# Causal blocks of the transposed scores: masked on GpSimd after the exponential instead of by TensorE matmuls before it

**Profiler page.** The page is one execution under the profiler, slowest core; times in us unless marked ns, Lnnn a source line. Parts: engine busy times, 40 slices in busy tenths (PEclk is TensorE's granted clock), DMA queues, the critical chain, the costliest instruction groups (busy, mean ns, idle before and its releaser), DMA issues.

```text
span 480.0 us, 9697 instructions
## 1 busy us (share of the span) xinstructions
PE 391.8 (82%) x3752; PEld 208.2 (43%) x3752; DVE 317.3 (66%) x647; ACT 243.7 (51%) x321; POOL 199.9 (42%) x172
## 2 busy tenths in 40 slices
PE   2803378799999989999999999999999997988750
PEld 1401144355555554545454545454545453543320
DVE  0202186366958995899589958985799589875316
ACT  0500111465566566656665666566656564665641
POOL 8520013315442439243925292529261924053150
PEclk9965595799999999999999999999999997997785
DMA  6579959498638853986297729871888174010002
GB/s 181 139 97 187 197 108 180 128 180 160 117 111 189 158 124 112 212 144 159 94 223 150 160 85 218 158 166 61 231 151 180 44 163 67 4 45 4 1 1 88
DMA packets 33550, 62.13 MB, mean 129 GB/s; under 512 B 4800, under 2 KB 11616, under 8 KB 33504
## 3 DMA queue, kind: packets, MB, share of 16 engines
q1 hardware_dynamic: 31808, 57.05, 55.7%
q0 software_dynamic: 1008, 3.67, 2.2%
q10 hardware_dynamic: 688, 0.79, 0.5%
HBM read 39.19 MB, written 20.99 MB: 125 GB/s over the span
## 4 chain that ended last, share of the span: by engine, by line
PE 42%; DVE 25%; issue 10%; DMA 9%; ACT 5%; POOL 4%; SPq 4%; DVEq 0%; POOLq 0%; ACTq 0%
PE ps_side L782 10%; PE ps_o L866 9%; DVE block_max L641 9%; PE ps_s L818 8%; PE ps_t L843 7%; SPq L294 3%; ACT probs L517 3%; DVE mean L702 3%; DMA scratch_K<-parts_k 2%; DVE squares L700 2%; DMA ctxT_sb<-in_ctxT 2%; PE ps_t L849 2%; PE ps_s L824 2%; PE ps_side L775 2%; PE ps_side L797 2%
## 5 line engine op out<-in xcount | busy, mean ns | idle before, releaser
L641 DVE TENSOR_REDUCE block_max<-ps_s 128x8 f32<-128x1024 f32 x160 | 193.1, 1219 | 99.9 <-PE ps_s L824 99.0
L517 ACT ACTIVATE probs<-ps_t 128x1024 f32<-128x1024 f32 x160 | 163.8, 1023 | 111.1 <-PE ps_t L849 110.9
L818 PE MATMUL ps_s<-stack_K,stack_Q 53*128 53x384 f32 (+3 forms) x512 | 83.1, 384 | 24.5 <-issue 14.2
L843 PE MATMUL ps_t<-stack_Q,stack_K 55*128 55x384 f32 (+3 forms) x512 | 81.4, 376 | 15.5 <-ACT probs L517 11.8
L866 PE MATMUL ps_o<-probs,v_op 128*32 128x512 f32 (+3 forms) x1024 | 93.1, 460 | 0.1
L818 PEld LDWEIGHTS ps_s<-stack_K,stack_Q 53*128 53x128 f32 x512 | 42.3, 192 | 89.8 <-issue 54.4
L466 POOL TENSOR_TENSOR acc<-acc,base 128x256 f32<-128x256 f32 x32 | 23.2, 726 | 93.5 <-DVE acc L684 92.0
L428 POOL TENSOR_TENSOR parts_k<-proj_k,parts_k 128x512 fp32r<-128x512 f32 x14 | 17.9, 1279 | 90.8 <-ACT parts_k L541 90.7
L843 PEld LDWEIGHTS ps_t<-stack_Q,stack_K 55*128 55x128 f32 x512 | 42.8, 195 | 27.5 <-ACT probs L517 22.8
L782 PE MATMUL ps_side<-ctxT_sb,wk_sb 128*128 128x512 f32 x60 | 34.5, 704 | 23.3 <-DMA ctxT_sb<-in_ctxT 13.8
L849 PE MATMUL ps_t<-triangle,select 64*128 64x128 bf16 (+1 forms) x640 | 43.9, 216 | 0.0
(11 more groups left out here) (99 smaller groups left out, 439.0 us busy)
## 6 DMA issues: line engine op xcount, KB each, us to landing
stack_K<-scratch_K SPq DMA_DIRECT2D x96, 128.0 KB, 4.5
stack_Q<-scratch_Q SPq DMA_DIRECT2D x96, 128.0 KB, 4.5
scratch_K<-parts_k SPq DMA_DIRECT2D x16, 512.0 KB, 4.0
scratch_Q<-parts_q SPq DMA_DIRECT2D x16, 512.0 KB, 5.9
ctxT_sb<-in_ctxT SPq DMA_DIRECT2D x8, 512.0 KB, 4.6
x_sb<-in_x SPq DMA_DIRECT2D x8, 512.0 KB, 7.2
xT_sb<-in_xT SPq DMA_DIRECT2D x7, 512.0 KB, 6.7
out<-y POOLq DMA_DIRECT2D x7, 512.0 KB, 3.4
```

The source lines that it names most:

```text
L517: nc.scalar.activation(probs[:, slot:slot + 2, :], ps_t[:], ACT.Exp, scale=SCALE).then_inc(p_ready, 1)
L641: v.tensor_reduce(dst, ps_s[n % 2][:].rearrange("p b (c k) -> p (b c) k", k=P), AX.X, ALU.max)\
L818: mm(banks[:, s, c:c + w], q_s[rows, pair, tile * P:(tile + 1) * P], k_s[rows, pair, 0:w], start=(k == 0), stop=False, skip_group_check=True)
L843: mm(ps_t[:, s, c:c + w], k_s[rows, pair, tile * P:(tile + 1) * P], q_s[rows, pair, S - w:S], start=(k == 0), stop=False, skip_group_check ...
```

**Starting point.**

| what | value |
|---|---|
| time, median of 3 | 480.65 us |
| profiled execution: its own time / its span | 481.74 us / 480.0 us |
| busy share of the span: PE, DVE, ACT, POOL | 82%, 66%, 51%, 42% |
| busy from 265 to 310 us (45 us): PE, DVE, ACT, POOL | 42.35, 35.64, 28.41, 24.52 us |
| granted TensorE clock from 130 to 400 us | 1.00 of full speed |
| triangle matmuls 64x128 on `ps_t` from 150 to 400 us | 252 |
| waits from 200 to 400 us: `probs` for `ps_t` / VectorE for `ps_s` / TensorE weights for the row maxima | 53.4 / 30.9 / 15.1 us |

**Reference program.**

```python
Q = jax.nn.relu(queries @ Wq.T + bq)
K = jax.nn.relu(keys @ Wk.T + bk)
V = jax.nn.relu(values @ Wv.T + bv)          # keys and values are both ctx
Qh, Kh, Vh = split_heads(Q), split_heads(K), split_heads(V)
scores = einsum('bhqd,bhkd->bhqk', Qh, Kh) / sqrt(16)
scores = where(key_mask == 0, NEG, scores)   # keys whose channels sum to 0
scores = where(causal == 0, NEG, scores)     # row q sees keys k <= q
attn = softmax(scores) * query_mask
out = einsum('bhqk,bhkd->bhqd', attn, Vh) + queries
out = gamma * (out - mean) / (std(ddof=1) + 1e-8) + beta
```

**Change tried.** The triangle matmuls of the transposed side go. After each exponential GpSimd sets to zero, by two `affine_select` on one or two 128x128 blocks each, the probabilities of keys that lie after the query. The products wait for the selects and stand one step later in TensorE's order, the copy of their result likewise, and the transpose of output group 2 goes from step 13 to 14. GpSimd's order is now written step by step: the mask first, then one piece of the other work; the addend is computed in two halves, the last scaling by row tiles of 128, and the value sum goes to step 16.

```diff
-PV_AFTER = {2: 0, 4: 1, 0: 2}
+PV_AFTER = {3: 0, 0: 1, 1: 2}
...
+            def causal(b, j):
+                n = b * STEPS + j
+                columns = [c for _, _, c, _ in key_pieces(j)]
+                first, step = columns[0] // P, (columns[-1] - columns[0]) // P or 1
+                slot = 2 * (j % GROUP_STEPS)
+                pool.wait_ge(p_ready, n + 1)
+                for s in range(2):
+                    blocks = probs[:, slot + s, :].rearrange("p (k c) -> p k c", c=P)
+                    blocks = blocks[:, first:columns[-1] // P + 1:step, :]
+                    g.affine_select(out=blocks, in_=blocks, compare_op=ALU.is_ge, fill=0.0, base=0,
+                                    pattern=[[0, len(columns)], [1, P]], channel_multiplier=-1).then_inc(p_masked, 1)
...
-            def addend(b):
+            def addend(b, part):
...
+                steps.done(g.tensor_tensor(base[:, tiles, :], v_sum[b % 2][:].unsqueeze(1).to_broadcast([P, 2, D]),
+                                           uniform[:, tiles].unsqueeze(2).to_broadcast([P, 2, D]), ALU.mult))
+                g.tensor_tensor(base[:, tiles, :], base[:, tiles, :], x_sb[b % 2][:, tiles, :], ALU.add)\
+                    .then_inc(base_ready, 1)
...
-            def leave(b):
+            def leave(b, q):
...
+                steps.done(g.tensor_tensor(y[:, q, :], y[:, q, :], gamma_sb[:], ALU.mult))
+                g.tensor_tensor(y[:, q, :], y[:, q, :], beta_sb[:], ALU.add).then_inc(y_scaled, 1)
...
+                for m in range(STEPS):
+                    at, j = transposed(t, m)
+                    if at is not None:
+                        causal(at, j)
+                    if b < B and m == 4:
+                        low("K", b, 0)
+                    if t >= 1 and m == 6:
+                        addend(t - 1, 0)
+                    if t >= 1 and m == 7:
+                        addend(t - 1, 1)
+                    if b < B and m == 8:
+                        low("Q", b, 0)
+                    if t >= 1 and m in (9, 11, 15, 19):
+                        if m == 19:
+                            residual(t - 1, 3)
+                        else:
+                            residual(t - 1, (m - 9) // 2 if m < 15 else 2)
+                    if t >= 2 and m in (10, 12, 13, 14):
+                        leave(t - 2, (10, 12, 13, 14).index(m))
+                    if b < B and m == 16:
+                        value_sum(b)
+                    if b < B and m == 17:
+                        low("K", b, 1)
+                    if b < B and m == 18:
+                        values(b)
+                    if b < B and m == 19:
+                        low("Q", b, 1)
...
-                columns = [c for _, _, c, _ in pieces]
-                for e in range(2):
-                    for s in range(2):
-                        rows = slice(s * SUB, (s + 1) * SUB)
-                        last = mm(diagonals(ps_t[:, s, :], columns, e), select[rows, e, :],
-                                  triangle[rows, 1, :].unsqueeze(1).to_broadcast([SUB, len(columns), SUB]),
-                                  start=False, stop=(e == 1), skip_group_check=True)
...
-                pe.wait_ge(p_ready, b * STEPS + group * GROUP_STEPS + (2, 4, 5)[step])
+                pe.wait_ge(p_masked, 2 * (b * STEPS + group * GROUP_STEPS + (2, 4, 5)[step]))
```

More of the change, by code:

```diff
@@ L50 @@
 SIDE = {0: ("VS", 0), 1: ("M", 1), 2: ("K", 0), 4: ("O", 0), 5: ("Q", 0), 7: ("V", 0), 8: ("V", 1), 9: ("O", 1),
-        10: ("V", 2), 11: ("M", 0), 12: ("V", 3), 13: ("O", 2), 14: ("KM", 0), 15: ("K", 1), 17: ("Q", 1), 19: ("O", 3)}
+        10: ("V", 2), 11: ("M", 0), 12: ("V", 3), 14: ("O", 2), 13: ("KM", 0), 15: ("K", 1), 17: ("Q", 1), 19: ("O", 3)}
 HIGH = {3: ("K", 0), 6: ("Q", 0), 16: ("K", 1), 18: ("Q", 1)}
@@ L210, in xattn @@
         p_ready = sem("p_ready")
+        p_masked = sem("p_masked")
         pv_done = sem("pv_done")
@@ L279, in load_x @@
                 if b >= 2:
-                    sp.wait_ge(base_ready, b - 1)
+                    sp.wait_ge(base_ready, 2 * (b - 1))
                     sp.wait_ge(query_ready, b - 1)
@@ L450, in values @@
                               ).then_inc(v_op_ready, 1)
-            def addend(b):
[L454 to L460, removed]
+            def addend(b, part):
+                tiles = slice(2 * part, 2 * part + 2)
+                if part == 0:
+                    pool.wait_ge(factor_ready, b * GROUPS + 1)
+                    steps.done(g.tensor_scalar(uniform[:], factor[0][:, :, 0], 0.5 / TINY, 1.0 / S, ALU.is_ge, ALU.mult))
+                    pool.wait_ge(read["VS"], nth("VS", b))
+                    pool.wait_ge(x_in, (b + 1) * 16)
+                steps.done(g.tensor_tensor(base[:, tiles, :], v_sum[b % 2][:].unsqueeze(1).to_broadcast([P, 2, D]),
+                                           uniform[:, tiles].unsqueeze(2).to_broadcast([P, 2, D]), ALU.mult))
+                g.tensor_tensor(base[:, tiles, :], base[:, tiles, :], x_sb[b % 2][:, tiles, :], ALU.add)\
+                    .then_inc(base_ready, 1)
             def residual(b, i):
@@ L464, in residual @@
                 pool.wait_ge(read["O"], nth("O", b, i))
-                pool.wait_ge(base_ready, b + 1)
+                pool.wait_ge(base_ready, 2 * (b + 1))
                 g.tensor_tensor(acc[b % 2][:, :, cols], acc[b % 2][:, :, cols], base[:, :, cols], ALU.add)\
                     .then_inc(resid_ready, 1)
-            def leave(b):
[L470 to L476, removed]
+            def leave(b, q):
+                pool.wait_ge(y_ready, b * NT + q + 1)
+                if q == 0:
+                    pool.wait_ge(w_in["G"], N_W)
+                steps.done(g.tensor_tensor(y[:, q, :], y[:, q, :], gamma_sb[:], ALU.mult))
+                g.tensor_tensor(y[:, q, :], y[:, q, :], beta_sb[:], ALU.add).then_inc(y_scaled, 1)
+                if q == NT - 1:
+                    pool.wait_ge(y_scaled, (b + 1) * NT)
+                    pool.dma_start(out[b].rearrange("(n p) d -> p n d", p=P), y[:]).then_inc(out_done, 16)
             low("Q", 0, 0)
@@ L558, in evacuate @@
                     if b >= 2:
-                        act.wait_ge(base_ready, b - 1)
+                        act.wait_ge(base_ready, 2 * (b - 1))
                     nc.scalar.activation(v_sum[b % 2][:], ps_side[:, 0:D], ACT.Copy).then_inc(read[kind], 1)
@@ L585, in _ @@
                         exponentials(b, j)
-                        if j % GROUP_STEPS == 0 and j > 0:
+                        if j % GROUP_STEPS == 1 and j > 1:
                             copy_output(b, j // GROUP_STEPS - 1)
-                    if j == 0 and t >= 1:
+                    if j == 1 and t >= 1:
                         copy_output(t - 1, GROUPS - 1)
@@ L675, in output_group @@
                 if i == 0 and b >= 1:
-                    dve.wait_ge(base_ready, b)
+                    dve.wait_ge(base_ready, 2 * b)
                 if i == 0 and b >= 2:
@@ L842, in scores_t @@
                         rows = slice(s * SUB, s * SUB + T_ROWS)
-                        mm(ps_t[:, s, c:c + w], k_s[rows, pair, tile * P:(tile + 1) * P], q_s[rows, pair, S - w:S],
-                           start=(k == 0), stop=False, skip_group_check=True)
-                columns = [c for _, _, c, _ in pieces]
-                for e in range(2):
-                    for s in range(2):
-                        rows = slice(s * SUB, (s + 1) * SUB)
-                        last = mm(diagonals(ps_t[:, s, :], columns, e), select[rows, e, :],
-                                  triangle[rows, 1, :].unsqueeze(1).to_broadcast([SUB, len(columns), SUB]),
-                                  start=False, stop=(e == 1), skip_group_check=True)
+                        last = mm(ps_t[:, s, c:c + w], k_s[rows, pair, tile * P:(tile + 1) * P],
+                                  q_s[rows, pair, S - w:S], start=(k == 0), stop=(k == len(pieces) - 1),
+                                  skip_group_check=True)
                 last.then_inc(t_full, 1)
@@ L875, in products_after @@
                     return
-                n = b * GROUPS + j // GROUP_STEPS - (step == 2)
+                n = b * GROUPS + j // GROUP_STEPS - (step > 0)
                 if n >= 0:
@@ L897, in _ @@
                         products_after(b, j)
-                    elif j == 0 and t == B:
-                        products(B - 1, GROUPS - 1, 2)
+                    elif j < 2 and t == B:
+                        products(B - 1, GROUPS - 1, j + 1)
                     job, b = side_of(t, m)
```

**Outcome.** New time over old: 1.099, so slower.

The changed kernel takes 527.35 us (median of 4 runs, 524.34 to 529.48) where the kernel before, run beside it, takes 480.44 us: a ratio of 1.099 (95% interval 1.090 to 1.108). The profiled execution after has a span of 527.8 us.

A forecast was written before the change was run, and what follows sets the result against it. TensorE was busiest (94% of the steady stretch), the chain 42% on it, 25% on VectorE. 2.5 plus 1.5 less 2, about 2 us a batch, 14 us over seven batches, gave 468 us, range 455 to 487.

The forecast's parts named there:

- TensorE saves 2.5 us a batch: Four triangle matmuls a step removed: 0.19 us a step, over thirteen TensorE steps of the chain 2.5 us a batch.
- The masks fit into GpSimd, at 0.28 and about 0.39 us each: 40 masks a batch, 13.9 us; GpSimd rises from about 25 to about 40 of 47.6 us, fitting on average.
- TensorE waits 1.5 to 2.5 us a batch for masks, all that they cost: Four steps near the batch's end: about 13 us of GpSimd work in 9 us; TensorE waits 1.5 to 2.5 us.
- The halves of the addend hold VectorE 1 to 2 us a batch less: VectorE's normalisation: GpSimd work cut into halves two steps apart holds it less, 1 to 2 of 4.2 us a batch.
- The later products give slack: TensorE's products near the batch's end: their extra step covers only part of the wait for masks; no separate size given.
- The way to slower, 491 us: backlog reaches VectorE's normalisation: GpSimd's backlog from batch end holds VectorE as long as before: net loss 1.5 us a batch, 491 us; slower 0.30.

**Why the prediction was wrong.**

**The main cause.** The masks gave GpSimd 109 us of work in a fixed order, and that work cost more than TensorE saved: with the masks left out altogether the changed kernel took 488.3 us, with them 527.35, so 39 us; the triangles that TensorE no longer computes are worth 13 to 14 us (501.1 with them put back for the masks, 488.3 without either). The rest, some 22 us, is the schedule made for the masks: products one step later, put alone into the kernel before, cost about 18 us (two runs, 501.2 and 496.8, for 480.6), GpSimd's pieces and order alone 7 to 8 (488.7, ratio 1.015).

**How the masks cost 39 us.** Small VectorE operations with their inputs in SBUF (products, sums, scalings, though not reciprocals) stand until the GpSimd operation beside them ends. With the masks ahead of it, GpSimd's other work runs later, beside the last operations of the normalisation, the row maxima and the output groups, and TensorE waits for the bank of the output group that VectorE is to read: 41.3 us in the whole run, 4.8 without the masks. Against the run without masks TensorE was also busy 8.4 us longer (394.2 for 385.8), and stood 3.9 us for masks and 2.7 us for a load; its other waits for VectorE became 10.7 us shorter. Together that is 40.8 us, by which the two profiled spans differ (527.8 and 487.0); what is left out is small and cancels.

By the timelines VectorE was held 41.5 us in all, without masks 31.8 and before 27.6: not much more, but elsewhere. The normalisation was held 14.9 us, before 27.4, and 18.9 us fell on one operation of the output groups, the product of reciprocal and query mask, which was hardly held in the other two. The masks themselves held VectorE 7.3 us, GpSimd's subtractions and values 22.6. Leaving out that one product gave about 16 us back (511.4 us), of which at most 5.9 are its own time (0.184 us, 32 times). With a write of the same length in each mask's place, which reads nothing, the kernel took 544.4 us: the masks' reading isn't needed for the loss, though these writes held VectorE 16.4 us themselves. After a wait of 4 us TensorE ran at half clock for a while (0.50 from 294 to 298 us, where four matmuls took 2.08 us for 1.14), hence the longer busy time; the schedule alone had already lowered the clock (0.94 without masks from 110 to 410 us, 0.91 with them, 0.99 before).

The Trainium skill, in "SBUF — State Buffer", section "Who interferes with whom", states that a VectorE instruction with two SBUF inputs contends with a GpSimd instruction that reads SBUF, not with one that only writes, and that the port pair that the two share is an exclusive lock. The trace agrees: the squares of 128x4 elements took 1.88 us beside a GpSimd operation of 1.89 us, and the product with the query mask 0.18 us at places in the run with writes in the masks' stead where such a write ran beside it. The section also says that reductions never contend on this chip; VectorE's reduction of 128x1024 elements from SBUF kept its 1.21 us.

**Point by point.**

- *TensorE saves 2.5 us a batch.* Right in kind, a little too high: 13 to 14 us over seven batches are 1.9 to 2.0.
- *The masks fit into GpSimd, at 0.28 and about 0.39 us each.* Right as a duration: 0.294 and 0.411 us.
- *TensorE waits 1.5 to 2.5 us a batch for masks, all that they cost.* The failed step. In the whole run the products stood 3.9 us for masks. GpSimd's load was charged only to those who wait for its results; it was paid by VectorE, whose operations wait for its end, and by TensorE behind VectorE: 39 us, some 5.6 a batch.
- *The halves of the addend hold VectorE 1 to 2 us a batch less.* Not by being halves: in the kernel before with GpSimd's pieces alone, four operations were held 4.6 us in a batch where two had been held 4.2 (1.88 and 2.33), for a held operation waits for the piece beside it, and while pieces remain the next one is held too. In the changed kernel the normalisation was held some 1.8 us a batch less (14.9 for 27.4 us), but its last operations were now the held ones, and that brought no gain.
- *The later products give slack* (the forecast charged nothing for them). Overlooked. Products fill TensorE's time while ScalarE computes the exponential and VectorE reads the bank of the transposes. One step later they fill neither: with the later products alone TensorE stood 25.3 us for exponentials, before 11.8, and 13.2 us for VectorE's readings of that bank, before 8.6; some 18 us in all, 2.6 a batch.
- *The way to slower, 491 us: backlog reaches VectorE's normalisation.* Half right. The largest of the three waits for the output bank in a batch, 4.0 to 4.3 us, came after the normalisation's last operations had been held 1.96 us by the second half of the addend and the subtraction of Q. The other two, 1.8 and 1.3 us, came behind the held product of the output groups, which the forecast did not have; and its 1.5 us a batch were far too few.

The forecast's sum was 2 us less a batch (480.65 less seven times 2 is 467, put down as 468). Measured, it was 6.7 us more: 1.9 to 2.0 less for the triangles, 5.6 more for the masks and some 3.2 more for the schedule, the halves' gain included in these.

**What stays open.** The 39 us are accounted for by TensorE's waits, not by experiments to the end: about 16 belong to the one product, and no run frees all of VectorE's held operations. Late loads took part (TensorE stood 2.7 us for the transposed queries, once), how much in all wasn't tried. What share of the busy time the clock's fall has by itself wasn't tried either. Why GpSimd's old order with masks (539.4 us) and the writes in the masks' stead (544.4 us) are dearer than the change itself is read only from the traces: an operation of the row maxima took 1428 and 1158 ns, after the change 421, and in the old order the products stood 17.1 us for masks.

**What to carry to other kernels.**

Before moving work to an idle-looking GpSimd, list the VectorE operations with all inputs in SBUF that stand ahead of what TensorE waits for: each can be held for a whole GpSimd operation, and new work shifts every later GpSimd operation onto other neighbours, even where nobody waits for its result. Before moving a filler such as the products by a step, look at which two latencies it covers where it is, and measure that move alone. Cutting GpSimd work into pieces frees VectorE only if VectorE gets a run of its operations between the pieces.

**What the runs showed of the hardware.**

The length of the held operation hardly matters: 4 elements a partition took 1.03, 1.24 and 1.23 us beside GpSimd pieces of 1.04, 1.27 and 1.28 us, and an operation with one SBUF input was held even beside GpSimd's memsets, through two in a row (`row_min`, 8 elements a partition, 0.52 us beside two memsets, 1.26 us where a subtraction ran ahead of them; 0.165 us in the kernel before). Reciprocals kept their time (169 ns for 4 elements in SBUF, before 170). After a stand of 4 us TensorE's granted clock was 0.50 in the four us that followed, and four matmuls of 257 columns took 2.08 us for 1.14.
